# Where ScalarE joins the transposed planes of the probabilities within a step

## The edit

In the first seven passes, the two copies of `p_joined` for unit s - 2 are called after the items that come first in the step and ahead of the exponentials of unit s. Before, they came behind these exponentials, behind the remaining items and behind some of the weight casts.

```diff
@@ a_step(g, s, joining): ScalarE @@
                 if joining and s == 1:
                     rows_joined(g, 0, last)
                     rows_hi(g, 0)
+                if 2 <= s <= T + 1:
+                    p_joined(g, s - 2)
                 if s == 1:
                     act.wait_ge(out_mm, unit(g, 0))
                     for name in ("o0", "o1"):
...
                 if s == 4:
                     for name in FIRST[1:]:
                         hi(name, arrived(g, name))
-                if 2 <= s <= T + 1:
-                    p_joined(g, s - 2)
                 if tile_at(JOIN_STEP, s, last) is not None:
                     rows_joined(g, JOIN_STEP[s], last)
```

## What the kernel has to compute

```python
def _gqa_swa_attention(q, k, v, slide):          # Hq 32, Hkv 8, D 128, slide 64
    qg = q.reshape(B, Hkv, G, N, D)
    s = jnp.einsum('bhgnd,bhmd->bhgnm', qg, k) * scale
    mask = (j <= i) & (i - j < slide)
    s = jnp.where(mask[None, None, None], s, -jnp.inf)
    p = jax.nn.softmax(s, axis=-1)
    o = jnp.einsum('bhgnm,bhmd->bhgnd', p, v)
    return o.reshape(B, Hq, N, D)
...
q = (x @ wq.T)...; k = (x @ wk.T)...; v = (x @ wv.T)...
attn = o @ wo.T
...
logits = x @ W_gate + b_gate
_, top_idx = jax.lax.top_k(logits, 2)
y_all = relu(einsum('bsd,edh->bseh', x, W_e) + b_e)
ffn = take_along_axis(y_all, top_idx).mean(axis=2)
...
xn = _layernorm(x)
return x + attn(xn) + ffn(xn)
```

## Baseline

| | before |
|---|---|
| time, median of 3 runs | 707.69 us |
| profiled execution | 706.1 us, span 704.4 us |
| TensorE matmul busy | 651.5 us (92%) |
| ScalarE busy | 438.1 us (62%) |
| VectorE busy | 317.9 us (45%) |
| GpSimd busy | 299.4 us (43%) |
| mean granted TensorE clock | 0.988 |
| chain that ended last | PE 64%, ACT 23%, DVE 7%, issue 5% |

### Its profile

How to read it: one execution, slowest core, us unless ns; L and a number is a source line. 1 busy time by engine, 2 the same in 40 slices (tenths; PEclk the granted TensorE clock), 3 DMA queues, 4 the chain that set the end, 5 groups by cost and what they waited for, 6 DMA issues and landing times.

```text
span 704.4 us, 10104 instructions
## 1 busy us (share of the span) xinstructions
PE 651.5 (92%) x3164; PEld 542.3 (77%) x3164; DVE 317.9 (45%) x662; ACT 438.1 (62%) x1030; POOL 299.4 (43%) x279
## 2 busy tenths in 40 slices
PE   8999988999899988999899987999899997999997
PEld 8888866788677876788677876788677875788886
DVE  6532146514554245533554255533555155432453
ACT  4552588655784478645785378656784468745753
POOL 3253165315562077313653067412744065511535
PEclk9999999999999999999999999999999999999999
DMA  8564668346954468525964468535964469534425
GB/s 300 194 244 148 186 162 200 89 87 187 222 135 80 161 159 200 103 58 176 232 155 77 141 162 212 108 57 177 217 158 87 119 182 216 102 75 163 104 69 186
DMA packets 129860, 107.24 MB, mean 152 GB/s; under 512 B 88240, under 2 KB 103600, under 8 KB 129840
## 3 DMA queue, kind: packets, MB, share of 16 engines
q1 hardware_dynamic: 124064, 92.58, 48.8%
q0 software_dynamic: 5776, 14.42, 10.2%
HBM read 69.23 MB, written 17.04 MB: 122 GB/s over the span
## 4 chain that ended last, share of the span: by engine, by line
PE 64%; ACT 23%; DVE 7%; issue 5%; POOL 1%; DMA 0%; ACTq 0%; DVEq 0%
PE p_item L1186 25%; PE p_out L1324 9%; PE p_o L1341 6%; PE p_y L1186 6%; PE p_item L1231 6%; ACT ring L777 5%; PE p_out L1330 4%; PE p_scores L1370 4%; ACT pT L755 3%; ACT w_e_hi L640 3%; ACT pT L757 3%; ACT w_q_hi L640 2%; DVE nmax L1087 1%; DVE oT_lo L1063 1%; ACT xgT_hi L747 1%
## 5 line engine op out<-in xcount | busy, mean ns | idle before, releaser
L506 POOL TENSOR_TENSOR w_e_lo<-stage,w_e_hi 128x1024 fp32r<-128x1024 f32 x46 | 112.4, 2537 | 165.9 <-ACT w_e_hi L640 165.9
L777 ACT ACTIVATE ring<-ring,nmax 128x96 f32<-128x96 f32 x224 | 81.3, 364 | 70.0 <-DVE nmax L1087 69.8
L1341 PE MATMUL p_o<-pT,v 128*128 128x256 f32 x256 | 70.3, 398 | 45.3 <-ACT pT L757 45.3
L1186 PE MATMUL p_item<-xT_hi,w_q_hi 128*128 128x512 f32 x256 | 106.7, 417 | 0.0
L1324 PE MATMUL p_out<-w_o_hi,oT_hi 128*128 128x512 f32 x252 | 101.3, 402 | 0.8 <-ACT oT_hi L805 0.7
L1186 PE MATMUL p_item<-xT_hi,w_q_lo 128*128 128x512 f32 x256 | 100.4, 392 | 0.0
L1186 PE MATMUL p_item<-xT_lo,w_q_hi 128*128 128x512 f32 x256 | 99.7, 390 | 0.0
L1324 PE MATMUL p_out<-w_o_lo,oT_hi 128*128 128x512 f32 x252 | 99.6, 395 | 0.0
L1341 PEld LDWEIGHTS p_o<-pT,v 128*128 128x128 f32 x256 | 46.8, 191 | 63.5 <-ACT pT L757 37.9
L1046 DVE TENSOR_TENSOR acc<-p_out,acc 128x512 f32<-128x512 f32 x63 | 43.2, 686 | 95.4 <-PE p_out L1330 95.4
L512 POOL TENSOR_TENSOR carry<-iota_e 128x1 f32<-128x1 f32 x69 | 17.5, 253 | 151.2 <-ACT y L802 96.7
(11 more groups left out here) (192 smaller groups left out, 1287.2 us busy)
## 6 DMA issues: line engine op xcount, KB each, us to landing
stage<-in_we SPq DMA_DIRECT2D x46, 512.0 KB, 4.9
stage<-in_wq SPq DMA_DIRECT2D x16, 512.0 KB, 4.9
stage<-in_wo SPq DMA_DIRECT2D x16, 512.0 KB, 7.5
be_b<-in_be SPq DMA_DIRECT2D x23, 256.0 KB, 3.4
v_rows<-qT SPq DMA_DIRECT2D x16, 256.0 KB, 2.1
v<-v_rows SPq DMA_DIRECT2D x16, 256.0 KB, 3.3
y_rows<-y POOLq DMA_DIRECT2D x3, 768.0 KB, 6.2
acc<-in_x SPq DMA_DIRECT2D x8, 256.0 KB, 8.4
```

What stands on the lines that cost most here:

```text
L506: nc.gpsimd.tensor_tensor(lo_ap, staged(name), F(hi_ap), ALU.subtract).then_inc(w_split, 1)
L777: e = nc.scalar.activation(pr[:, s % 2, c, :], pr[:, s % 2, c, :], ACT.Exp, bias=nmax[:, s % 2, c:c + 1], scale=1.0, accum_out=rsum[:, s % ...
L1186: ins = nc.tensor.matmul(out_ap, a, b, start=(n == 1), stop=(n == 3 * len(terms)))
L1341: ins = nc.tensor.matmul(p_o[:, jj * 256:(jj + 1) * 256], v[:, b, t, jj, :], pT[:, jj, :, :], start=True, stop=True)
```

## Measured

The kernel now needs 3.7% less time.

The kernel takes 681.89 us after the change (median of four runs, 679.56 to 683.08) against 707.59 us before: a ratio of 0.963, 95% interval 0.9598 to 0.9663. The prediction was 678 us, between 670 and 692.

What follows compares the result with a forecast made beforehand. TensorE was taken as the limit over most of a pass, but waiting for ScalarE in steps 2 to 6. Seven passes times 4.3 us, or 30 us, gave 678 us, between 670 and 692 us.

Steps and rivals of the forecast that it cites:

- the rest of a pass: From step 7 on, TensorE was full before the change and keeps the gain, some 4 to 5 us by then.
- the wait removed in step 2: Heads of step 2 start 2.2 us earlier, but the expert's matmuls come only about 1.4 us earlier.
- The first of them: Expert's matmuls in step 4: the chain through joined expert rows and their low part comes about 1.4 us earlier.
- The walk through ScalarE's list: Following ScalarE's order through a pass gave gains of 1.4 us by step 3, 3.3 by step 5, 4 to 5 by step 7.
- The other two: Heads of steps 4 and 6: waits of 1.50 and 1.4 us behind exponentials and weight casts go nearly whole.
- 1.6 us of low clock behind the wait of step 2: Behind the first wait, from 343 to 346 us, the clock is 0.52; this slow stretch was put at 1.6 us.
- The strongest way to a slower time: ScalarE waits for late transposes ahead of the exponentials; 1 us in one step of each pass beyond the lost gain: 715 us.

## Review

### Why the prediction was right, and where a step of it was off

The main cause of the 25.7 us (707.59 to 681.89 us) is that ScalarE's list no longer puts other work between TensorE and the joined probabilities. TensorE waited 45.3 us ahead of heads for the second copy of the join; after the change it waits 2.0 us. What stood in the way differs by step: in step 2 a copy that waited for the item's matmuls, in step 4 2.0 us of weight casts, in step 6 exponentials that waited 2.5 us for VectorE's maxima. With the join moved forward in these three steps alone the kernel took 675.5 us.

The prediction said that TensorE limits the rest of a pass and keeps the gain. That was right: from step 7 on it had no waits before and has none now.

It said that the wait removed in step 2 is only partly kept. That was right too: with the move in step 2 alone the kernel took 697.0 us, 10 us less and not seven times 2.2. Of the wait of 2.20 us, 1.42 us came back at once at the output projection, and the wait of the next step was 1.72 us from the second pass on, about as long as it had been before in passes without low clock (1.75 us).

Its sum was 7 times 4.3 us, and the 4.3 us are three gains: 1.4 us by the time of the expert's matmuls in step 4, 1.5 us at heads of step 4 and 1.4 us at heads of step 6. A pass of the changed kernel without low clock is 4.3 us shorter than one of before (75.99 against 80.29 us, both counted from the item in step 2), but not by these terms.

The first of them was too large. These rows of TensorE are the last matmul of the item in step 2 and the first of the expert's matmuls in step 4, in the kernel before:

```profile
339.01 0.39 PE L1186 MATMUL p_item<-xT_hi,w_q_lo 128*128 128x512 f32 x1
...
350.56 0.48 PE L1186 MATMUL p_y<-w_e_hi,xgT_hi 128*128 128x512 f32 x1
```

and in the changed kernel:

```profile
329.70 0.39 PE L1186 MATMUL p_item<-xT_hi,w_q_lo 128*128 128x512 f32 x1
...
340.40 0.50 PE L1186 MATMUL p_y<-w_e_hi,xgT_hi 128*128 128x512 f32 x1 [1.87 <-DVE xgT_lo L1052]
```

From start to start they lie 11.55 us apart before and 10.70 us after: a gain of 0.85 us. The walk through ScalarE's list left out VectorE's. In step 3 the join delays the exponentials by 1.5 us, and VectorE, which has the low part of the expert rows behind its share of the softmax, comes to them 0.8 us late. With the join of step 3 alone put back, that part takes 10.05 us, which is 1.5 us less than before, and the kernel 673.6 us.

The other two were a little too small. From the expert's matmuls to heads of step 4 the gain was 1.66 us, and from there to heads of step 6 it was 1.69 us, where the waits had been 1.50 and 1.46 us. So it was luck that the three made 4.3 us: one was 0.55 us too large, and the others together about as much too small.

The step that failed is the clock after the change. The prediction saw 1.6 us of low clock behind the wait of step 2, and its sum has no term for low clock afterwards. The clock falls near half in four of seven passes after the change too, at 1.6 us each (a pass of 77.6 us against 76.0). Now TensorE sets the pace there and pays in full. Four times 1.6 us are 6.4 us; seven times 4.3 us less these leave 23.7 us, and the profiled span fell by 23.1 us. That execution was one of the two slower ones of the four, at a mean clock of 0.990; the other slow one had 0.987, and those of 680.7 and 679.6 us had 0.992. The low clock of before, which the prediction put at 1.6 us, was hardly a loss: three passes with it took 80.18 to 80.30 us and one without it 80.18 us, since TensorE would have waited for ScalarE anyway. Only in a fourth, where the low clock lay on heads of step 2, did the pass take 80.95 us.

The strongest way to a slower time, late transposes that hold up the exponentials, did not happen. ScalarE shows no idle time ahead of any of the 56 first copies of the join.

What the time would be without the harm of step 3 is measured: with the join forward in every step but that, 673.6 us, 8.3 us less than the change as made. A pass takes 75.3 to 75.6 us there against 76.0 us for a pass of the changed kernel without low clock. Between the two profiled executions, which lie 9.4 us apart, this makes about 3 us, and the 6.4 us of low clock make the rest: the clock stays whole there from 110 to 661 us. That the clock falls because of the 1.87 us wait for the expert rows is argued, not shown. The runs with parts of the move in which this wait did not stand, and one in which it was 1.16 us, kept the full clock from behind the first pass to the end of the seventh; the one with the move in every step but step 2 had a wait of 1.7 to 1.9 us there, and low clock behind it in four passes. Against it stand three of the seven passes of the changed kernel, which have the wait and no low clock, and the kernel before, which had low clock in five passes without it, behind the wait of step 2. No run changed the clock alone.

### What to carry to other kernels

Moving a copy forward in an engine's list pays in those steps where a consumer sits idle for it, and can cost where something behind it feeds another engine's list; so judge it step by step, and move it only where it pays. Here three steps of eight gave 31 us, one took back 8 us, and the other four gave about 2 us.

When a wait goes, look for the next wait in each engine's list, not only in that of the engine which changed. And before counting a stretch of low clock as a cost, compare passes with and without it: where another engine set the pace it cost about 0.1 us at most here, and 0.8 us where it lay on matmuls for which that engine waited. Once the other engine no longer set the pace, it cost 1.6 us each time.

### What the runs showed of the hardware that was not expected

The low clock doesn't follow the total of waits. With the move in step 2 alone TensorE waits 1.42, 1.72, 1.52 and 1.41 us in a pass, and apart from the first pass and the end the clock stays whole: 1.00 from 110 to 661 us. After the change it waits less, 1.42, 0.29 and 1.87 us, and the clock falls in four of seven passes. From the second pass on these three waits are the same to 0.01 us in the passes where it fell and where it did not. With VectorE making the low part of the expert rows ahead of its softmax these waits are 1.42, 0.29 and 1.16 us, and behind the first pass the clock does not fall there. What decides between these passes stays open.

The Trainium skill, in "TensorE: Matmul & The Clock Gate", section Part 1, has matmuls of 512 columns start 426.7 ns apart at 1.2 GHz and about 216 ns at 2.4 GHz. The trace agrees with the first at 0.43 us; at the full clock they stand 0.23 us apart here, a little more than the second.

The Trainium skill, in the same page, "TensorE: Matmul & The Clock Gate", section "A second HAM failure mode", tells of a kernel in which short idle times between groups of matmuls make the clock fall again and again. The trace of the changed kernel agrees, in four passes of seven; the kernel with the join of step 3 put back has waits of 1.42 and 1.72 us, and there the clock does not fall behind the first pass.
